# First attention stage: another order of work on PE, ScalarE and VectorE within a block

## What was changed

The order of the calls in three loops is changed; every call stays, with its waits and signals. On ScalarE k and v are evicted ahead of q, oT (`pvT_out`) ahead of the transposed normalised rows (`x2T_out`), and attT (`oT_out`) behind the last exponential. On PE the values come ahead of the transpose of the normalised rows, the router's count and logits behind the transposes, the k and v projection ahead of `transpose_o`, and the q projection ahead of the output projection. On VectorE the routing weights of a group come behind `combine`.

```diff
@@ a_act
                 for b in range(-3, NB + 7):
-                    q_out(b + 1)
                     k_out(b + 1)
                     v_out(b + 1)
+                    q_out(b + 1)
+                    pvT_out(b - 1)
                     x2T_out(b - 3)
-                    pvT_out(b - 1)
                     high(b)
                     xnT_out(b + 2)
                     mT_out(b)
                     cexp(b)
                     expo(b, 0)
                     expo(b, 1)
-                    oT_out(b - 1)
                     expo(b, 2)
                     expo(b, 3)
+                    oT_out(b - 1)
                     normalise_x(b + 3)
                     normalise_x1(b - 2)
@@ a_pe
                 for b in range(-3, NB + 6):
                     scores(b)
+                    values(b - 1)
                     transpose_x1(b - 3)
-                    values(b - 1)
+                    unseen(b - 1)
+                    transpose_x(b + 2)
+                    transpose_back(b - 1)
                     if last_of(b - 4) is not None:
                         count(last_of(b - 4), b - 3)
                     logits(b - 3)
-                    unseen(b - 1)
-                    transpose_x(b + 2)
-                    transpose_back(b - 1)
                     transpose_m(b)
                     scores_t(b)
+                    project_kv(b + 2)
                     transpose_o(b - 1)
-                    project_kv(b + 2)
-                    project_o(b - 1)
                     if b == -2:
                         values_bias()
                     project_q(b + 2)
+                    project_o(b - 1)
@@ a_dve
                 for b in range(-3, NB + 7):
-                    if last_of(b - 5) is not None:
-                        weights_out(last_of(b - 5))
                     residual(b - 2)
                     maxima(b)
                     top(b - 3)
...
                     combine(b - 1)
+                    if last_of(b - 5) is not None:
+                        weights_out(last_of(b - 5))
                     if last_of(b - 3) is not None:
                         hots(last_of(b - 3))
```

## What the kernel has to compute

```python
# first attention: 16 heads of 16, context rows of the same token class only
q = split_heads(layernorm(x) @ Wq.T + bq) / sqrt(16)
k = split_heads(ctx @ Wk.T + bk)
v = split_heads(ctx @ Wv.T + bv)
scores = einsum('bhqd,bhkd->bhqk', q, k) + (1 - mask) * NEG
lm = tok[:, :, None] == tok[:, None, :]
attn = softmax(where(lm, scores, NEG))
x = x + merge_heads(einsum('bhqk,bhkd->bhqd', attn, v)) @ Wo.T + bo
# router of the first experts
logits = layernorm(x) @ router_w.T
top_w, top_idx = top_k(softmax(logits), 2)
```

## Where the time went without the edit

| | before |
|---|---|
| median of 3 runs | 1602.74 us (1601.77 to 1604.52) |
| profiled execution, own time | 1597.5 us |
| its span in the trace | 1595.7 us |
| PE busy | 1381.3 us (87%) |
| DVE (VectorE) busy | 846.2 us (53%) |
| ACT (ScalarE) busy | 821.7 us (51%) |
| POOL (GpSimd) busy | 669.4 us (42%) |

### One profiled run, no edit

The page is one execution under the profiler, slowest core; times in us unless marked ns, Lnnn a source line. Parts: engine busy times, 40 slices in busy tenths (PEclk is TensorE's granted clock), DMA queues, the critical chain, the costliest instruction groups (busy, mean ns, idle before and its releaser), DMA issues.

```text
span 1595.7 us, 37441 instructions
## 1 busy us (share of the span) xinstructions
PE 1381.3 (87%) x12922; PEld 1117.2 (70%) x12922; DVE 846.2 (53%) x2343; ACT 821.7 (51%) x1904; POOL 669.4 (42%) x935
## 2 busy tenths in 40 slices
PE   5987888878744999999999699999994699999996
PEld 4776676667531666667666588888884599999985
DVE  3675665566571232323223267777775366666664
ACT  3775666666422555555455355555552344555442
POOL 3224443443446333333320245666665344444422
PEclk8999899899767999999999899999997799999998
DMA  4323333333203899998788422322221343343431
GB/s 114 101 91 85 85 90 85 90 85 83 41 24 81 169 199 199 186 176 172 149 159 161 103 74 88 87 84 81 80 77 47 87 131 112 122 128 112 130 114 49
DMA packets 280856, 172.76 MB, mean 108 GB/s; under 512 B 212990, under 2 KB 259424, under 8 KB 280676
## 3 DMA queue, kind: packets, MB, share of 16 engines
q1 hardware_dynamic: 257940, 134.65, 37.3%
q0 software_dynamic: 18608, 32.14, 7.4%
q10 hardware_dynamic: 4128, 3.57, 0.7%
HBM read 93.40 MB, written 31.80 MB: 78 GB/s over the span
## 4 chain that ended last, share of the span: by engine, by line
PE 71%; ACT 8%; issue 6%; DVE 5%; DMA 3%; another core or an unknown queue 3%; POOL 2%; SPq 0%; ACTq 0%; DVEq 0%; POOLq 0%
PE psum L2263 13%; PE psum L1333 11%; PE psum L1320 11%; PE psum L2276 7%; PE psum L1800 3%; PE psum L1881 3%; PE psum L1806 3%; ACT qeo L546 2%; PE psum L793 2%; PE psum L1871 2%; PE psum L722 2%; PE psum L735 2%; PE psum L810 2%; PE psum L796 1%
## 5 line engine op out<-in xcount | busy, mean ns | idle before, releaser
L1256 DVE SCALAR_TENSOR_TENSOR b_h<-b_hid,b_h 128x1024 f16<-128x1024 f32 x71 | 87.0, 1226 | 285.7 <-ACT b_h L1285 280.0
L2263 PE MATMUL psum<-d_xT,d_w 128*128 128x256 f16 (+1 forms) x2304 | 230.0, 256 | 3.8 <-DVE d_xT L2352 2.9
L1320 PE MATMUL psum<-arena,b_xT 128*128 x852 | 198.9, 383 | 25.3 <-DMA b_xT<-b_x 23.6
L2263 PEld LDWEIGHTS psum<-d_xT,d_w 128*128 128x128 f16 x2304 | 199.7, 98 | 24.5 <-issue 2.5
L1333 PE MATMUL psum<-arena,b_hT 128*128 x1704 | 203.6, 276 | 13.6 <-DMA b_hT<-b_h 9.7
L1333 PEld LDWEIGHTS psum<-arena,b_hT 128*128 128x128 f16 x1704 | 167.1, 99 | 54.5 <-issue 21.2
L1320 PEld LDWEIGHTS psum<-arena,b_xT 128*128 128x128 f16 x852 | 84.0, 99 | 115.2 <-issue 31.9
L1280 ACT ACTIVATE b_hid<-psum 128x512 f32<-128x512 f32 x142 | 84.5, 597 | 136.3 <-PE psum L1320 88.7
L1167 POOL DMA_INDIRECT b_xg<-dram_normed,b_gi x71 | 67.2, 947 | 207.3 <-DVE b_x L1249 195.6
L2317 ACT ACTIVATE d_sg<-psum 128x256 f32<-128x256 f32 (+1 forms) x192 | 65.8, 348 | 145.0 <-PE psum L2263 136.2
L2362 DVE SCALAR_TENSOR_TENSOR d_hf<-psum,d_sg 128x256 f32<-128x256 f32 (+1 forms) x192 | 71.1, 379 | 105.1 <-ACT d_sg L2317 87.8
(11 more groups left out here) (319 smaller groups left out, 3026.6 us busy)
## 6 DMA issues: line engine op xcount, KB each, us to landing
d_wst<-in_L_w SPq DMA_DIRECT2D x64, 384.0 KB
stage<-in_L_w SPq DMA_DIRECT2D x32, 512.0 KB
dram_expert_rows<-b_ys SPq DMA_DIRECT2D x71, 128.0 KB
ctxT<-in_ctxT SPq DMA_DIRECT2D x64, 128.0 KB, 2.1
dram_normed<-xn SPq DMA_DIRECT2D x64, 128.0 KB
x<-in_x SPq DMA_DIRECT2D x32, 128.0 KB, 3.6
dram_x<-xnew SPq DMA_DIRECT2D x32, 128.0 KB
c_x<-dram_x SPq DMA_DIRECT2D x32, 128.0 KB
```

Source lines behind the costliest of these rows:

```text
L1256: dve.scalar_tensor_tensor(out=h16[:, p, 1, :], in0=hid[:, p, :], scalar=H_SCALE, in1=h16[:, p, 0, :], op0=ALU.mult, op1=ALU.subtract).the ...
L1320: i = pe.matmul(psum[:, 1 + 2 * p + half, :], xT[:, j % NT, px, c, :], weights(e, c, pw, half * 512, 512), start=(n == 0), stop=(n == len( ...
L2263: i = pe.matmul(psum[:, q, m * n:(m + 1) * n], w16[:, fc % RING, pw, col:col + P], xT[:, p, px, c, at:at + n], start=(k == 0), stop=(k == ...
```

## Measured

Faster: a run takes 2.6% less time than it did.

| | before | after |
|---|---|---|
| median of 8 runs each | 1599.16 us (1596.03 to 1604.52) | 1559.11 us (1554.81 to 1560.85) |
| profiled execution: own time, span | 1597.5 us, 1595.7 us | 1560.6 us, 1558.8 us |
| first expert matmul starts, in the trace | 488.36 us | 449.65 us |

The ratio is 0.9741, 95% interval 0.9724 to 0.9758: 40 us faster. The span fell by 36.9 us, and the first expert matmul moved forward by 38.7 us; the whole gain lies in the first attention stage.

A forecast was written before the change was run, and what follows sets the result against it. It took a block's path between PE and ScalarE as the bound, with ScalarE the loop afterwards. Of at most 35 us from PE's wait for v, 24 to 32 us is kept: 1575 us, 8 times in 10 between 1556 and 1594.

The forecast's parts named there:

- The wait and its place: First attention stage: PE idles for v ahead of the normalised row's transpose, 30.3 us over 26 blocks, 1.17 us a block.
- Which part does it: Values straight after the scores on PE, k and v before q on ScalarE: 1.17 us a block leaves the path.
- What is given back: First attention stage: ScalarE becomes the loop, so only 0.8 to 1.0 us a block, 24 to 32 us, is kept.
- The bound of 35 us: First attention stage: the most to gain, 1.17 us a block over some 30 steady blocks.
- The wait for attT: Before PE's output projection: attT comes 1.4 us later, but the wait, 9.9 us in 26 blocks, stays about as small.
- The other side: Late q holds x's transposition, late attT the output projection: 0.4 us a block, 13 us more, 1616 us; slower 0.08.

## Afterwards

### Why the prediction was right, and where a step of it missed

**The outcome.** The kernel became 40 us faster (1599.16 to 1559.11 us). The main cause is that ScalarE evicts k and v ahead of q: with that one swap alone, everything else as before, the kernel took 1552.3 us (ratio 0.9714, 0.967 to 0.9757). The rest of the change added nothing that can be measured: the whole change has 0.9741 (0.9724 to 0.9758). Below, an undisturbed block is one without a burst of GpSimd's indirect stores of token numbers, four to a burst, which recur with each group of four blocks.

**The wait and its place: right.** The prediction named PE's wait for v ahead of a transpose that shares v's PSUM bank, 30.3 us between 100 and 450 us, 1.17 us a block. After the change that wait is 0. One block of the kernel before (start and duration in us; idle time and its releaser in brackets):

```profile
204.41 1.50 ACT L546 ACTIVATE qeo<-psum,qbias,qscale 128x128 f32<-128x128 f32 x4 [1.30 <-PE psum L774]
...
206.30 0.41 ACT L566 ACTIVATE v<-psum 128x256 f32<-128x256 f32 x1
...
206.86 0.41 PE L824 MATMUL psum<-ident,xn 128*128 128x128 f32 x2 [1.26 <-ACT v L566]
...
207.20 1.08 PE L735 MATMUL psum<-pT,v 128*32 128x128 f32 x32
```

The Trainium skill ("PSUM — Partial Sum Buffer", Engine vs sequencer instructions) says that matmuls start and complete in program order; the trace agrees: before, the values matmuls, whose inputs were long there, began only behind the transpose that had waited 1.26 us in the block at 206.86 us.

**Which part does it: not separated.** The prediction named two parts, the values going first and k and v going first, without saying which was enough. The swap that puts k and v ahead of q does it all, as the time for it was there: before, ScalarE stood 1.30 us idle for the q projection, and the eviction of k and v fits in front. The values going ahead of the transpose on PE, alone, gave 1586.26 us, a third: in an undisturbed block PE then waited 0.24 us for v and 0.47 us for x2T behind it.

**What is given back: the step that missed.** The prediction said that ScalarE would become the loop and that only 0.8 to 1.0 us a block, 24 to 32 us, would be kept, of 35 us at most. Nothing of the 1.17 us was given back in an undisturbed block: it went from 11.65 to 10.30 us, 1.35 us less, with PE busy 9.96 of 10 us from 197 to 207 us and ScalarE 8.12. PE, not ScalarE, is the loop there. ScalarE's work does not follow almost without a gap, as the prediction had it: it is busy 8.65 of 11.65 us in an undisturbed block before and 8.30 of 10.30 us after. The bound of 35 us was too low as well, as 40 us came: it took 1.17 us, a mean over 26 blocks of which 24 had the wait, but an undisturbed block had 1.26 us of it, and PE's whole idle time there fell from 1.46 to 0.16 us. Hence 1575 us forecast and 1559 us measured, within the range of 1556 to 1594 us but near its lower end. A part of the difference is the level: the kernel before was timed at 1599.16 us here and at 1602.74 us in the runs that the prediction had.

**The wait for attT: missed.** PE's wait for attT ahead of the output projection was to stay about as small as 9.9 us; between 100 and 450 us it became 26.7 us (from 60 to 360 us, inside the stage in both kernels, 7.5 before and 17.7 us after). But it is no cost of the undisturbed block: in the changed kernel with GpSimd's token stores left out, no such wait is left from 100 to 345 us. It arises where the exponentials start late, behind a burst of stores. With attT put back between the second and the third exponential of the changed kernel the time was 1557.55 us, not different: PE waited less (11.4 against 17.7 us from 60 to 360 us), but ScalarE now waited 15.3 us for the transposed attention.

**The other side: it did not come, and another one was not seen.** The prediction's way to a slower kernel was that late q holds the transposition of x and late attT the output projection, 13 us. With k and v alone put ahead of q, and in the whole change, PE has no wait for q ahead of that transposition from 60 to 360 us, and putting attT back changed nothing that can be measured. What did cost 56 us (1655.64 us) was PE's tail moved alone, the k and v projection ahead of the transpose of the attention and the q projection ahead of the output projection, with ScalarE's old order. attT, between the exponentials, then waits on ScalarE for that transpose (23.4 us from 60 to 360 us), PE's wait for v grows from 29.0 to 37.6 us, and the granted clock is 0.79 instead of 0.94. In the changed kernel with attT put back, the wait of attT on ScalarE is there too, 15.3 us, but PE has none for v, and the time does not differ from the changed kernel's. Which of the other moves spares it the cost was not tried; k and v ahead of q are a likely one, as they take the wait for v away.

**Not seen at all.** That blocks are not alike. Rows of a long stretch gave means over blocks of 11.65 and of up to 17.5 us; GpSimd's indirect stores of token numbers, which make the long ones, cost about 47 us in the old order (1554.94 us, ratio 0.9708, without them) and stayed in the new one (1521.74 us without them). The forecast multiplied a mean by 30 blocks; that it held rests on the wait for v being nearly the same in nearly all blocks, 24 of 26, the longest 1.3 us.

### What to carry to other kernels

Where one engine evicts several results from PSUM, evict first those that were computed first and that block a bank; an idle engine waiting for the youngest result is a place to put the older ones. What one move in a software pipeline costs depends on the order of the other engines around it: PE's tail, moved alone, cost 56 us here, and inside the whole change the same tail cost nothing that can be measured, with attT put back or not. So try the parts of a reordering alone and taken out of the whole. Read the period of single blocks from an instruction that occurs once in each before multiplying a mean.

### What the hardware showed that was not expected

Bursts of four indirect stores on GpSimd, about 1 us each, delay the other engines' hand-over. In the changed kernel ScalarE's exponentials began 4.34 us after its last work, at 170.29 us, although the second scores were done at about 167.3 us by the timeline; the burst's last store had begun at 169.26 us. Without the stores no wait for "remote" of ScalarE is left between 100 and 345 us (42.8 us in 10 waits from 100 to 450 us with them), and the kernel is about 47 us faster in the old order (1554.94 us). What holds the signal was not found.

Behind such a stop PE runs slower. Windows of the changed kernel (stretch; length; busy us of PE, PEld, DVE, ACT and POOL, instructions in brackets; granted clock; DMA share; GB/s):

```profile
166.00:170.00 4.00, 4.00 (x52) 3.41 (x42) 3.76 (x14) 0.00 (x0) 3.09 (x4) 1.00 0.03 3
170.00:173.00 3.00, 0.61 (x5) 0.42 (x4) 0.40 (x2) 2.68 (x6) 1.81 (x4) 0.92 0.01 0
173.00:177.00 4.00, 3.82 (x36) 2.91 (x40) 1.03 (x3) 3.28 (x10) 0.44 (x2) 0.50 0.82 55
177.00:180.00 3.00, 3.00 (x48) 2.20 (x41) 2.40 (x4) 0.33 (x1) 2.73 (x5) 0.61 0.72 262
```

Behind 2.56 us in which PE stood idle, the granted clock is 0.50 from 173 us on, the lower level of 1.2 GHz, and the four output matmuls take 2.07 us; at 159.82 us, at a granted clock of 1.00, they took 1.03 us. The Trainium skill ("TensorE: Matmul & The Clock Gate", Part 1: The HAM clock gate) says that a gate sets the array's clock to 1.2 or 2.4 GHz by how busy the engine has been; the trace agrees, with 0.50 granted from 173 to 177 us and 1.00 from 180 to 185 us.
